# Second layer of a graph stack: unscaled attention rows, b1 folded into v's rows, and copies moved between engines

### What is the reference?

```python
def _L1_gnn_ref(H, adj, Wq, Wk, Wv, W1, b1, W2, b2):
    q = H @ Wq
    k = H @ Wk
    v = H @ Wv
    scores = q @ k.T
    masked_scores = scores - (1.0 - (adj > 0)) * 1e6
    att = softmax(masked_scores, axis=-1)
    h = relu((att @ v) @ W1 + b1)
    return relu(h @ W2 + b2)

x = layernorm(x + _L0_gnn_ref(x, adj, ...))   # first layer, gated
x = layernorm(x + _L1_gnn_ref(x, adj, ...))   # the second layer
x = layernorm(x + _L2_gnn_ref(x, adj, ...))   # third: attention over all pairs
x = layernorm(x + _L3_gnn_ref(x, adj, ...))   # fourth: attention over edges
```

### What does the change do?

The scaling by the reciprocal row sum is taken out of the attention rows. b1 is added to v's rows as DVE copies them out of PSUM (ACT did that copy before). relu is applied to the unscaled hidden rows. The reciprocal is multiplied into the output of W2, where b2 is added, in one DVE instruction per tile, and a second one applies relu and adds the residual. The transposes use four banks instead of two; DVE copies three of them and ACT the fourth (before, ACT copied three and DVE one). The bias matmuls of PE are gone. The order of the statistics, powers and normalisations on DVE is written out anew.

```diff
-            sp.dma_start(b1c[:, :], b1.rearrange("(n o) -> n o", o=1)).then_inc(S("l1_in"), DMA)
-            sp.dma_start(b2r[:, :], b2.rearrange("(o n) -> o n", o=1)).then_inc(S("l1_in"), DMA)
+            for n, w in enumerate((b1, b2)):
+                sp.dma_start(b12[:, n, :], w.rearrange("(o n) -> o n", o=1).broadcast_to([P, H])).then_inc(S("l1_in"), DMA)
...
-            def scale_att(t):
+            def v_rows1(n, a, b):
+                dve.wait_ge(S("l1_in"), 7 * DMA)
+                dve.wait_ge(S("v_done"), n)
+                V.tensor_tensor(vv[:, a:b, :], bank[:, 1, a * H:b * H].rearrange("p (t h) -> p t h", t=b - a),
+                                b12[:, 0, :].unsqueeze(1).broadcast_to([P, b - a, H]), ALU.add).then_inc(S("v_copied"), 1)
+
+            def copy_att1(t):
+                dve.wait_ge(S("att_t_done1"), t + 1)
+                V.tensor_copy(att_t[:, :, t * P:(t + 1) * P],
+                              bank[:, T1[t], :].rearrange("p (a b) -> p a b", a=T)).then_inc(S("att_t_v1"), 1)
+
+            def scale_out(t):
                 dve.wait_ge(S("exp1"), t + 1)
                 link(V.reciprocal(rinv[:, t:t + 1], sums[:, t:t + 1]))
-                V.tensor_scalar(att[:, t, :], att[:, t, :], rinv[:, t:t + 1], None, ALU.mult).then_inc(S("scaled1"), 1)
-
-            def residual1(t):
                 dve.wait_ge(S("l1_out"), t + 1)
-                V.scalar_tensor_tensor(u[:, t, :], bank[:, 4 + t, 0:H], 0.0, xs[1][:, t, :], ALU.max,
+                link(V.scalar_tensor_tensor(cand[:, t, :], bank[:, OUT1[t], 0:H], rinv[:, t:t + 1], b12[:, 1, :],
+                                            ALU.mult, ALU.add))
+                V.scalar_tensor_tensor(u[:, t, :], cand[:, t, :], 0.0, xs[1][:, t, :], ALU.max,
                                        ALU.add).then_inc(S("u_ready"), 1)
 
-            mask1(0)
-            for t in range(1, T):
+            v_rows1(1, 0, 3)
+            for t in range(3):
                 mask1(t)
-                scale_att(t - 1)
-            scale_att(T - 1)
-            copy_att(1, 2)
+            v_rows1(2, 3, 4)
+            mask1(3)
+            for t in range(3):
+                copy_att1(t)
+            scale_out(0)
+            scale_out(1)
+            tile_stats(2, 0)
+            scale_out(2)
+            tile_stats(2, 1)
+            variance(2, 0, 2)
+            scale_out(3)
+            tile_stats(2, 2)
+            variance(2, 2, 3)
+            normalise(xs[2], 4, 0, 2)
+            tile_stats(2, 3)
+            variance(2, 3, 4)
+            normalise(xs[2], 5, 2, 3)
+            normalise(xs[2], 6, 3, 4)
...
-            exp_att(1, 0)
-            exp_att(1, 1)
-            copy_att(1, 0)
-            exp_att(1, 2)
-            copy_att(1, 1)
-            exp_att(1, 3)
+            for t in range(T):
+                exp_att(1, t)
             hidden(0)
+            act.wait_ge(S("att_t_done1"), 4)
+            Sc.copy(att_t[:, :, 3 * P:4 * P],
+                    bank[:, T1[3], :].rearrange("p (a b) -> p a b", a=T)).then_inc(S("att_t_a1"), 1)
             hidden(1)
-            copy_att(1, 3)
             hidden(2)
             hidden(3)
...
-            second_bias(0)
-            second_bias(1)
+            keep_warm(1, 2)
+            transpose_att(1, "exp1", 0)
             pe.wait_ge(S("v_copied"), 2)
-            keep_warm(1, 2)
-            transpose_att(1, "scaled1", 0)
-            second_bias(2)
-            keep_warm(1, 2)
-            transpose_att(1, "scaled1", 1)
-            second_bias(3)
-            keep_warm(1, 2)
+            keep_warm(2, 2)
+            transpose_att(1, "exp1", 1)
+            keep_warm(2, 2)
+            transpose_att(1, "exp1", 2)
             hidden(0)
+            transpose_att(1, "exp1", 3)
             hidden(1)
-            transpose_att(1, "scaled1", 2)
+            hidden(2)
             second_layer(0)
-            transpose_att(1, "scaled1", 3)
-            hidden(2)
+            hidden(3)
             second_layer(1)
-            hidden(3)
             second_layer(2)
             second_layer(3)
```

More of the change, by code:

```diff
@@ L122, in bass_gnn_resnorm_stack @@
         w_v1 = sb("w_v1", [P, H], fp32)
-        b1c = sb("b1c", [P, 1], fp32)
-        b2r = sb("b2r", [1, H], fp32)
+        b12 = sb("b12", [P, 2, H], fp32)
         wg = sb("wg", [P, H], fp32)
@@ L245, in bass_gnn_resnorm_stack @@
         X_T = (None, (3, 7, 3), (2, 3, 2), (3, 0, 1))
+        T1, OUT1 = (0, 1, 4, 5), (6, 7, 0, 4)
         S1, S2, WH, OUT2 = 3, 5, 1, (4, 6, 7, 2)
@@ L397, in _, with layer_powers @@
             pool.wait_ge(S("constants_ready"), 1)
+            def layer_powers(layer, groups):
+                for n in groups:
+                    norm_power(1 + len(X_GROUPS) * layer + n, *X_GROUPS[n])
             for layer in range(3):
-                for n, (a, b) in enumerate(X_GROUPS):
-                    norm_power(1 + len(X_GROUPS) * layer + n, a, b)
+                layer_powers(layer, range(3))
             def weigh_rows(k):
@@ L798, in norm_of_layer @@
                 normalise(xs[n], first + 2, 3, 4)
-            norm_of_layer(2, residual1)
             def mask2(t):
@@ L1200, in take_q @@
                 Sc.mul(qt[:, a * P:b * P], bank[:, 0, a * P:b * P], -1.0).then_inc(S("q_copied"), 1)
[L1202 to L1205, removed]
             take_q(1, 0, 3)
-            take_rows("v", 1, 0, 3)
             take_xt(1, 2)
             take_q(2, 3, 4)
-            take_rows("v", 2, 3, 4)
             def exp_att(layer, t):
@@ L1219, in hidden @@
                 act.wait_ge(S("h_done"), t + 1)
-                Sc.activation(ht[:, t * P:(t + 1) * P], bank[:, 2 + t % 2, 0:P], ACT.Relu,
-                              bias=b1c[:, 0:1]).then_inc(S("h_ready"), 1)
-            exp_att(1, 0)
-            exp_att(1, 1)
-            copy_att(1, 0)
-            exp_att(1, 2)
-            copy_att(1, 1)
-            exp_att(1, 3)
+                Sc.activation(ht[:, t * P:(t + 1) * P], bank[:, 2 + t % 2, 0:P], ACT.Relu).then_inc(S("h_ready"), 1)
+            for t in range(T):
+                exp_att(1, t)
             hidden(0)
+            act.wait_ge(S("att_t_done1"), 4)
+            Sc.copy(att_t[:, :, 3 * P:4 * P],
+                    bank[:, T1[3], :].rearrange("p (a b) -> p a b", a=T)).then_inc(S("att_t_a1"), 1)
             hidden(1)
-            copy_att(1, 3)
             hidden(2)
@@ L1524, in transpose_att @@
                 for j in range(T):
-                    last = nc.tensor.transpose(bank[:, t % 2, j * P:(j + 1) * P], att[:, t, j * P:(j + 1) * P],
-                                               ident[:, :])
+                    last = nc.tensor.transpose(bank[:, T1[t] if layer == 1 else t % 2, j * P:(j + 1) * P],
+                                               att[:, t, j * P:(j + 1) * P], ident[:, :])
                 last.then_inc(S(f"att_t_done{layer}"), 1)
             def att_copied(layer, t):
-                if t == 2:
-                    pe.wait_ge(S(f"att_t_v{layer}"), 1)
+                if layer == 1 and t < 3:
+                    pe.wait_ge(S("att_t_v1"), t + 1)
+                elif layer == 1:
+                    pe.wait_ge(S("att_t_a1"), 1)
+                elif t == 2:
+                    pe.wait_ge(S("att_t_v2"), 1)
                 else:
-                    pe.wait_ge(S(f"att_t_a{layer}"), (1, 2, None, 3)[t])
+                    pe.wait_ge(S("att_t_a2"), (1, 2, None, 3)[t])
             def queries(a, b):
@@ L1565, in _ @@
             scores1(1, 3, 4).then_inc(S("scores1"), 1)
+            pe.wait_ge(S("v_copied"), 1)
             node_rows(1, w_v1[:, :], 3).then_inc(S("v_done"), 1)
@@ L1573, in hidden @@
                 for j in range(T):
+                    if t >= 2 and j == 0:
+                        pe.wait_ge(S("h_ready"), t - 1)
                     last = MM(bank[:, 2 + t % 2, 0:P], vv[:, j, :], att_t[:, j, t * P:(t + 1) * P], start=(j == 0),
@@ L1576, in hidden @@
                 last.then_inc(S("h_done"), 1)
-            def second_bias(t):
-                pe.wait_ge(S("masked1"), t + 1)
-                MM(bank[:, 4 + t, 0:H], ones_row[0:1, :], b2r[0:1, :], start=True, stop=False, skip_group_check=True)
             def second_layer(t):
                 pe.wait_ge(S("h_ready"), t + 1)
-                MM(bank[:, 4 + t, 0:H], ht[:, t * P:(t + 1) * P], w12[:, 1, :], start=False,
-                   stop=True, skip_group_check=True).then_inc(S("l1_out"), 1)
-            second_bias(0)
-            second_bias(1)
-            pe.wait_ge(S("v_copied"), 2)
-            keep_warm(1, 2)
-            transpose_att(1, "scaled1", 0)
-            second_bias(2)
-            keep_warm(1, 2)
-            transpose_att(1, "scaled1", 1)
-            second_bias(3)
-            keep_warm(1, 2)
+                pe.wait_ge(S("masked1"), T)
+                MM(bank[:, OUT1[t], 0:H], ht[:, t * P:(t + 1) * P], w12[:, 1, :], start=True,
+                   stop=True).then_inc(S("l1_out"), 1)
```

(14 more changed lines are left out.)

### What does the profiler show before the change?

How to read it: one execution, slowest core, us unless ns; L and a number is a source line. 1 busy time by engine, 2 the same in 40 slices (tenths; PEclk the granted TensorE clock), 3 DMA queues, 4 the chain that set the end, 5 groups by cost and what they waited for, 6 DMA issues and landing times.

```text
span 156.9 us, 2723 instructions
## 1 busy us (share of the span) xinstructions
PE 118.0 (75%) x946; PEld 82.6 (53%) x948; DVE 116.5 (74%) x344; ACT 61.8 (39%) x138; POOL 56.7 (36%) x118
## 2 busy tenths in 40 slices
PE   0554494989998896789999898899999879980000
PEld 0121162766765575556886577346485779970000
DVE  7879999768856954866656699785497990988972
ACT  3652585299003430145742581674326431300000
POOL 8157777777777777110004001200002420030120
PEclk9999999999999999999999999999999999999555
DMA  5954222122212231000000000000000000000001
GB/s 166 325 142 113 80 50 53 48 48 59 53 41 54 47 65 46 4 0 0 4 0 0 0 0 0 6 0 0 0 4 2 0 4 0 0 2 17 0 0 50
DMA packets 5765, 5.82 MB, mean 37 GB/s; under 512 B 1652, under 2 KB 4471, under 8 KB 5751
## 3 DMA queue, kind: packets, MB, share of 16 engines
q0 software_dynamic: 1280, 2.62, 7.0%
q1 hardware_dynamic: 4470, 3.02, 6.5%
HBM read 5.38 MB, written 0.26 MB: 36 GB/s over the span
## 4 chain that ended last, share of the span: by engine, by line
PE 38%; DVE 33%; issue 10%; POOL 9%; ACT 5%; DMA 2%; POOLq 1%; DVEq 0%
POOL by_edge L385 7%; PE bank L1684 6%; DVE lists L445 3%; PE bank L1718 3%; DVE hot_col L494 3%; PE bank L1574 2%; PE bank L1545 2%; PE bank L1703 2%; PE bank L1398 2%; DMA by_edge<-in_L_gnn_edge_table_dram,edge_at 2%; DVE by_edge L506 2%; DVE lists L475 2%; PE bank L1343 2%; POOL rstd L394 2%; DVE hot_row L488 2%
## 5 line engine op out<-in xcount | busy, mean ns | idle before, releaser
L385 POOL DMA_INDIRECT by_edge<-in_L_gnn_edge_table_dram,edge_at x40 | 40.5, 1012 | 16.9 <-issue 11.6
L394 POOL TENSOR_TENSOR rstd<-var_eps,half_neg 128x1 f32<-128x1 f32 (+2 forms) x13 | 8.7, 671 | 55.7 <-DVE var_eps L706 32.5
L1343 PE MATMUL bank<-keep,ones 128*128 128x512 f16 x43 | 13.7, 429 | 3.7 <-DVE squares L440 3.7
L1398 PE MATMUL bank<-by_edge 128*128 128x128 f32 x80 | 11.7, 285 | 2.4 <-DVE by_edge L514 2.0
L408 POOL TENSOR_TENSOR arena<-by_edge,arena 128x512 f32<-128x512 f32 x3 | 3.7, 1246 | 23.3 <-DVE arena L939 20.9
L1398 PEld LDWEIGHTS bank<-by_edge 128*128 128x128 f32 x80 | 10.0, 191 | 3.8 <-issue 2.6
L1718 PE MATMUL bank<-arena,by_edge 128*128 128x136 f32 x80 | 10.5, 282 | 0.6 <-DVE arena L948 0.6
L834 DVE TENSOR_TENSOR lists<-bank,lists 128x512 f32<-128x512 f32 x10 | 6.9, 690 | 5.5 <-ACT lists L1268 5.5
L1096 ACT ACTIVATE near<-place,centre 128x128 f16<-128x128 f16 (+3 forms) x17 | 8.3, 533 | 6.3 <-DVE centre L469 6.3
L1718 PEld LDWEIGHTS bank<-arena,by_edge 128*128 128x128 f32 x80 | 9.7, 190 | 0.8 <-DVE arena L948 0.8
L1387 PE MATMUL bank<-early,hot_col 128*128 128x128 bf16 x120 | 9.0, 229 | 1.0 <-DVE by_edge L514 0.7
(11 more groups left out here) (224 smaller groups left out, 277.9 us busy)
## 6 DMA issues: line engine op xcount, KB each, us to landing
A<-in_adj_dram SPq DMA_DIRECT2D x4, 256.0 KB, 3.6
by_edge<-in_L_gnn_edge_table_dram,edge_at POOLq DMA_INDIRECT x40, 2.7
x<-in_x_dram SPq DMA_DIRECT2D x1, 256.0 KB, 5.0
early<-in_x_t_dram SPq DMA_DIRECT2D x1, 256.0 KB, 3.8
out_dram<-u SPq DMA_DIRECT2D x4, 64.0 KB, 1.6
early<-in_L_gnn_w_hh_dram SPq DMA_DIRECT2D x1, 192.0 KB, 4.0
early<-in_L_gnn_w_ih_dram SPq DMA_DIRECT2D x1, 192.0 KB, 4.6
w<-in_L_gnn_W_dram SPq DMA_DIRECT2D x2, 64.0 KB
```

The lines of the kernel that those rows point to most:

```text
L385: G.indirect_dma_start(out=t_edge[:, k, c, :], out_offset=None, in_=edge_table, in_offset=bass.IndirectOffsetOnAxis(ap=edge_at[:, k, c:c + ...
L394: G.tensor_tensor(rstd[:, a:b], var_eps[:, a:b], half_neg[:, a:b], ALU.pow).then_inc(S("rstd_ready"), 1)
L1343: MM(bank[:, b, :], ones16[:, :], keep16[:, :], start=True, stop=True)
L1398: last = MM(bank[:, AGG, a * P:(a + 1) * P], t_edge[:, k, c, :], to_row[:, k, c, :], start=False, stop=False, skip_group_check=True)
```

### How fast was the old version?

| what | value |
|---|---|
| time, median of 3 (lowest to highest) | 160.35 us (159.71 to 160.92) |
| the profiled execution's own time | 159.08 us |
| span of its profile | 156.9 us |
| PE busy | 118.0 us (75%) |
| DVE busy | 116.5 us (74%) |
| ACT busy | 61.8 us (39%) |
| POOL busy | 56.7 us (36%) |

### What did the forecast say?

PE was taken to bound the changed stage up to W2's output, then the DVE and POOL tail; earlier W2 outputs against a longer tail summed to about +1.2 us, giving 161.5 us, range 159.6 to 162.6.

### Faster or slower?

The edit cost 1.9% of the run time.

| | before | after |
|---|---|---|
| time, median of 4 (lowest to highest) | 160.03 us (159.48 to 160.92) | 163.46 us (162.84 to 164.18) |
| ratio to before, 95% interval | 1 | 1.0192 (1.0141 to 1.0243) |
| the profiled execution's own time | 159.08 us | 164.18 us |
| span of its profile | 156.9 us | 162.0 us |
| mean granted TensorE clock over the span | 0.964 | 0.922 |

The change costs 3.4 us, about 2%. Executions of one kernel differ by stretches at the lower clock that some have and others have not; the ratios leave out those that took over 1.5% longer than the fastest of their kernel, and two of the profiles further down (the old order, and the old order with fillers) are of such executions.

The account below looks back on a forecast made before the run.

Parts of the forecast that it names:

- PE bounds the stage up to W2's outputs, DVE and POOL behind it: Changed stage: PE bounds it up to W2's output, then the DVE and POOL tail, which the third layer's masks await.
- PE's list gets shorter, tile 1's output comes about 0.4 us and the last about 1.5 us sooner: PE up to W2's outputs: bias matmuls (0.7 us in front, about as much between transposes) and waits of last tiles go.
- The added instructions and DVE's order make the first normalise 1.4 us and tile 3's 0.7 us later, and the first mask 1.2 to 1.3 us later: DVE tail: about 0.55 us more per tile; three tiles' outputs and statistics, and the fourth output, precede the first normalise.
- The delay reaches the first mask, and nothing else moves: Third layer's start: most of the 1.4 us reaches its first mask, at about 89.0 us instead of 87.71.
- Nothing later gives it back: After the third layer's first mask: no later part recovers the delay, so the sum is about +1.2 us.

### Why was the prediction wrong?

The main cause of the loss is TensorE's clock, which the forecast did not look at. It foresaw a slower kernel by about 1.2 us, with 161.5 us as the likeliest time and 162.6 us as the upper end; the change took 163.46 us against 160.03. In the changed kernel PE waits 2.60 us for the first normalised rows, and then the granted clock is 0.50 from about 85.4 to 95.6 us of the span. With ten more filler matmuls (products that nothing uses) in that pause and nothing else changed, the clock stayed at 1.00 and the kernel took 160.44 us, 0.2% above the kernel before (interval -0.2% to +0.6%): 3.0 of the 3.4 us were the clock's (2.8 us by the two ratios, each to the kernel before as timed beside it).

- **PE bounds the stage up to W2's outputs, DVE and POOL behind it.** This held. After W2's products DVE has no gap, and PE waits for it.
- **PE's list gets shorter, tile 1's output comes about 0.4 us and the last about 1.5 us sooner.** Right in direction, and both gains were put too low: DVE takes tile 1's output at 81.45 us in the changed kernel, which is 8.22 us after the last products of the second layer's scores (73.23); before, it took it at 81.12 us, 9.02 us after them (72.10). That is 0.8 us sooner. PE's last product with W2 ends 8.73 us after the last scores (81.96 less 73.23) instead of 10.83 (82.93 less 72.10), which is 2.1 us sooner.
- **The added instructions and DVE's order make the first normalise 1.4 us and tile 3's 0.7 us later, and the first mask 1.2 to 1.3 us later.** The mechanism held, and the size was put one and a half to over two times too high. With the clock held by the fillers, and counted from the last scores, the first normalise came 0.91 us later (83.39 less 71.60, against 82.98 less 72.10), tile 3's 0.30 us later and the first mask 0.67 us later. Tile 1's output, 0.4 us sooner than forecast, pays back most of the difference at the first normalise.
- **The delay reaches the first mask, and nothing else moves.** This is the step that failed. The forecast shifted PE's list behind the late normalise as a block, with the durations of the rows before. It saw neither that the same shift opens a pause of PE, since W2's products end 2.1 us sooner while the first normalise comes later, nor that the products behind a pause need not run at the old rate. Two fillers took 0.43 us before the pause and 0.85 us after it; the column products of the third layer took 0.85 and 1.22 us instead of 0.70 and 0.71. From the last scores to the first mask that made 18.26 us instead of 16.28 at the full clock, and from the mask to the end 70.51 instead of 69.22: 3.27 us in the two profiles, and 3.0 us between the two times.
- **"Nothing later gives it back."** True, and incomplete: later stretches added to it. The unchanged third layer lost 1.3 us of its own, since the clock came back only at about 95.6 us, 4 us behind the first mask. Leaving out the ten fillers of the third layer, eight of which stood for 3.2 us of the chain, did not help (164.03 us): the clock then stayed low until about 98.7 us, and the attention's own transposes and products took the slow rate.

The page "TensorE: Matmul & The Clock Gate" of the Trainium skill says, in its Part 1 on the clock gate, that the throttled rate is the default state and that activity releases it. The trace agrees: the fall follows PE's pause of 2.60 us, and the clock came back 3 us later when the fillers that were PE's work were left out.

What stays open: how the remaining loss parts between the added instructions and DVE's order. Counted from the last scores to the first mask, single profiles say 0.3 us each, but with DVE's old order and a filled pause the kernel took 160.56 us, 0.5% above before (interval 0.0 to 1.1%), and with the new order and a filled pause 160.44 us, so the times don't tell them apart.

### What carries over to other kernels?

When a change makes PE's part shorter and the tail behind it longer, look at the pause that opens between the two before moving the rest of the list along: fillers that were enough for the old pause may not cover the new one, and their number belongs to the change. Read the granted clock by windows in a profile of the changed kernel first, since unchanged stages that get slower are the sign of it. Fillers that seem to stand on the chain need not cost what they take there: leaving ten of them out gained nothing here (164.03 us against 163.46), since the clock then came back later.

### What did the runs show of the hardware?

In these traces neither the length of PE's pause nor its busy share tells by itself whether the clock falls. With DVE's old order put back alone in the changed kernel, the pause was 1.46 us, and the ten executions lay in two groups of mean clock, 0.928 to 0.931 and 0.949 to 0.963. In its profile PE resumed at 84.26 us and the clock fell only after that: 0.87 as the mean of 84 to 86 us, 0.50 from 86 us on. The same shows in code that the change doesn't touch. At 24 to 27 us PE is nearly as idle in both profiles, 0.97 us busy before and 1.05 us after, but what follows differs. The end of the pause and the windows of before, and then of after:

```profile
27.09 0.18 PE L1352 MATMUL bank<-lists,before 128*128 128x4 f16 x1 [2.11 <-DVE half L449]
```

```profile
24.00:27.00 3.00, 0.97 (x11) 0.46 (x12) 2.78 (x7) 1.55 (x4) 2.20 (x3) 1.00 0.19 44
27.00:30.00 3.00, 2.91 (x36) 2.62 (x37) 2.65 (x11) 0.00 (x0) 2.39 (x3) 1.00 0.22 59
```

```profile
27.19 0.18 PE L1371 MATMUL bank<-lists,before 128*128 128x4 f16 x1 [2.14 <-DVE half L455]
```

```profile
24.00:27.00 3.00, 1.05 (x11) 0.32 (x8) 2.76 (x6) 0.89 (x4) 2.39 (x3) 1.00 0.25 56
27.00:30.00 3.00, 2.81 (x25) 2.23 (x26) 1.82 (x8) 0.00 (x0) 2.16 (x3) 0.57 0.17 44
```

Behind a pause of 2.11 us the clock was 1.00 in one execution, and behind one of 2.14 us it was 0.57 in the other. One thing differed ahead of the pause, and the column of the granted clock doesn't show it, as it reads 1.00 there in both: the same twelve products of `early` and `hot_col` took 0.83 us at 23.00 us before and 1.49 us at 22.49 us after, as they take 0.84 and 1.46 us behind the pause. So in this execution of the changed kernel PE was at the lower rate until shortly ahead of the pause. Whether that decides the fall was not tested.

This stretch accounts for more than the 1.1 us by which the two profiles differ ahead of the changed stage. DVE takes a set of edge indices ahead of that pause at 24.34 us before and at 24.20 us after, but a later tile of `hot_col` at 32.60 and at 34.24 us: 1.8 us are lost between, of which later stretches give some back. The changed kernel with a filled pause, the same code there, kept the clock at 1.00 over this stretch and reached its last scores at 71.60 us against 73.23.
